# Attention loops with other entries and ends, and no idle products of TensorE in the program

## The chip, the cores and the metric

One Trainium2 chip, eight cores. Each core runs the whole network on one batch row of 512 tokens by 128 channels; the cores do not talk to each other. The metric is the time of the slowest core in device microseconds, as the median of several runs.

## The reference, cut to what matters

```
x = x + 0.5 * relu_mlp(layernorm(x))          # layer 0: 128 -> 512 -> 128
x = x + latent_attention(layernorm(x))        # layer 1: 16 heads of 64, keys and values from a latent of 32
x = x + 0.5 * relu_mlp(layernorm(x))          # layer 2: the same weights as layer 0
x = x + 0.5 * fp4_ffn(layernorm(x))           # layer 3: silu(gate) * up, both operands rounded to FP4
x = x + causal_attention(layernorm(x))        # layer 4: 16 heads of 8, probabilities times a decay table
x = x + 0.5 * fp4_ffn(layernorm(x))           # layer 5: the same weights as layer 3
```

Both attentions are causal: softmax over keys up to the query, L = 512. In layer 1 query and up-projected key weights are first multiplied with each other (`wqk`), so that scores are products of a query of 32 numbers with the latent row, and `wvo` joins value and output weights in the same way. In FP4 layers a block of 16 values is scaled by its largest magnitude, rounded to the E2M1 grid and scaled back.

## The kernel before, in words

Every engine has a program of its own, written out by hand, and semaphores join them: no scheduler decides anything. The tokens are four tiles of 128 (`T`); stages outside of the attention loops work in two halves of two tiles (`HALVES`).

**An attention loop** (`att_tensor`, `att_scalar`, `att_vector`, lines 420 to 800) handles heads in four groups of four. A group has ten units, a pair of heads five: `natural(n)` makes the masked scores of unit n in bank n % 5 (L457, mask L466), VectorE takes the negated row maxima (`top`, L731 to L737, for units 0, 1 and 2, and 3 and 4 of a pair), ScalarE the exponentials (`exps`, L625), TensorE turns the probabilities by identity (`turn_unit`, L485, five units later), ScalarE (L635) or VectorE (L748, L750) copies them out of the bank, and TensorE multiplies with the values (`values`, L513). The inverse row sums are widened by ScalarE (L645), turned (L523), and multiplied in (L769); `att_output` (L607) is the output product. Every engine runs the same steps n with its own lag. In layer 4 the decay table is multiplied in by VectorE in the copy, or, for what ScalarE copied, by GpSimd afterwards (L845).

**The entry** of an attention. Scores are products over 96 rows: high and low parts of queries and keys in rounded FP32, stacked as three bands of 32 rows. A projection (L528, L532: 512 columns) is copied by ScalarE as the high part (L659, L663), VectorE subtracts it for the low part (L777, L782), and DMAs of SyncE's queue spread both to the bands (`att_sync`, L859 to L873; `att_sync_all`, L890, L893). In layer 1 the latent row is projected with its weights repeated three times and so lies in all bands at once (L535). In layer 4 ScalarE and GpSimd then make four masked copies of the keys (`mask_keys`, L669, L834). In layer 1 the entry also holds `output_weights` (L1436, 16 small products) and, on VectorE, the last two of five steps that prepare the FP4 weights (L1358, L1361), which GpSimd goes on with (L1249 to L1253).

**Idle products.** `warm` (L186 to L188) multiplies the identity with itself into a bank that nobody reads; a product leaves two records in the trace. A table sets how many stand where: 3 and 14 ahead of the loops of layers 1 and 4, 8 ahead of layer 2, 12 between layers 3 and 4, and in layers 3 and 5 12 and 26 ahead of the first half, 7 after it, 12 ahead of the turning of the product and 6 between its halves: 125 in all.

```
WARM = dict(start=0, half=0, x=(12, 26), halves=(7, 7), product=(12, 12), second=6,
            norm=12, natural=1, relu=8, rows=(14, 3))
```

**FP4 layers** (`gated`): VectorE quantises x of a half (L986 to L1018), TensorE turns it (L242) and multiplies with gate and up (L931), ScalarE takes silu (L964), VectorE multiplies (L1036) and quantises the product, TensorE turns it (L944) and multiplies down (L954), VectorE adds the residual (L1045).

## Time and profile before

| | |
|---|---|
| median of 3 runs | 235.07 us (234.48 to 235.34) |
| the profiled execution, its own time | 234.92 us |
| its span, slowest core (core 0) | 233.2 us; 1.7 us lie around it |
| spans of the eight cores | 227.7 to 233.2 us |
| mean granted clock of TensorE by core | 0.946 to 0.978 of full speed |
| busy on core 0 | PE 193.1 us (83%), VectorE 158.6 (68%), ScalarE 120.8 (52%), GpSimd 47.3 (20%) |
| chain that ended last | PE 46%, VectorE 25%, ScalarE 14%, issue 6%, DMA 4% |
| layer 1, first projection to first residual | 24.6 to 95.7 us |
| layer 2 and the FP4 layer 3 | 95.7 to 133.8 us |
| layer 4, first projection to first residual | 137.7 to 200.9 us |
| layer 5 | 200.9 to 233.2 us |

PE is TensorE's matmuls and PEld its weight loads; DVE, ACT, POOL and SP are VectorE, ScalarE, GpSimd and SyncE; a q behind the name is that engine's queue of instructions. TensorE runs at 2.4 GHz (granted clock 1.00) or at 1.2 GHz (0.50); a figure between is a stretch that holds both. The chain is the work followed back from the last instruction to what released it. A busy share of an engine says little here: the idle products are part of PE's.

### The profile page before, as it was taken

How to read it: one execution, taken by the hardware profiler on the slowest of the kernel's cores; microseconds unless marked ns; L12 is line 12 of the kernel's file. 1: busy time of each engine (PE TensorE's matmuls, PEld its weight loads, DVE VectorE, ACT ScalarE, POOL GpSimd, SP SyncE). 2: the span in 40 equal slices, each digit the busy share in tenths (PEclk: the TensorE clock that was granted, in tenths of full speed). 3: DMA queues.
4: the chain of work that ended last, by engine and by line, in shares of the span. 5: the costliest groups of instructions: out<-in, count | busy, mean ns of one | idle time of the engine just before them, and what ended most of it. 6: DMA issues, size and time to landing. Idle time of an engine off the chain costs nothing.

```text
span 233.2 us, 4657 instructions; the slowest of 8 cores (227.7 to 233.2 us)
## 1 busy us (share of the span) xinstructions
PE 193.1 (83%) x1757; PEld 154.0 (66%) x1757; DVE 158.6 (68%) x410; ACT 120.8 (52%) x380; POOL 47.3 (20%) x65
## 2 busy tenths in 40 slices
PE   0797879987799887979997788888888897897955
PEld 0587366766587666769776667676666675875844
DVE  2216867977869781528899632688695957489980
ACT  2242337994987962148221424689696966312201
POOL 4505056000000000121100112595423222110000
PEclk9999797999999999999999799689999999999985
DMA  4652099994000000000000004500000000000001
GB/s 100 173 127 73 22 165 130 131 127 142 3 3 0 3 1 0 3 3 1 0 0 0 3 0 122 149 3 1 3 1 3 0 3 0 3 0 3 1 0 45
DMA packets 8598, 9.02 MB, mean 39 GB/s; under 512 B 1728, under 2 KB 5888, under 8 KB 8576
## 3 DMA queue, kind: packets, MB, share of 16 engines
q1 hardware_dynamic: 7088, 7.41, 17.2%
q10 hardware_dynamic: 1488, 1.31, 1.9%
q8 instruction: 14, 0.23, 0.4%
q14 instruction: 8, 0.07, 0.1%
HBM read 3.74 MB, written 0.26 MB: 17 GB/s over the span
## 4 chain that ended last, share of the span: by engine, by line
PE 46%; DVE 25%; ACT 14%; issue 6%; DMA 4%; POOL 2%; SPq 2%; POOLq 0%; ACTq 0%; DVEq 0%
PE banks L485 13%; ACT probs L625 8%; PE banks L513 8%; PE banks L457 6%; PE banks L264 4%; PE banks L954 2%; DVE nrm L226 2%; PE banks L466 2%; ACT arena L635 2%; POOL rstd L219 2%; DVE arena L986 2%; PE banks L528 2%; DVE arena L1015 2%; DVE arena L1012 2%; DVE arena L997 2%
## 5 line engine op out<-in xcount | busy, mean ns | idle before, releaser
L625 ACT ACTIVATE probs<-banks,nmax 128x256 f32<-128x256 f32 (+3 forms) x128 | 65.8, 534 | 7.1 <-DVE nmax L731 4.8
L485 PE MATMUL banks<-ident,probs 128*128 128x128 f32 x304 | 49.8, 286 | 11.3 <-ACT probs L625 9.4
L485 PEld LDWEIGHTS banks<-ident,probs 128*128 128x128 f32 x304 | 34.7, 146 | 16.9 <-ACT probs L625 13.7
L219 POOL TENSOR_TENSOR rstd<-ve,half_neg 128x2 f32<-128x2 f32 x12 | 8.3, 698 | 116.7 <-DVE ve L212 116.7
L188 PE MATMUL banks<-ident 128*128 128x128 f32 x250 | 30.0, 275 | 0.0
L188 PEld LDWEIGHTS banks<-ident 128*128 128x128 f32 x250 | 29.2, 192 | 1.0 <-issue 0.2
L625 ACT ACTIVATION_READ_ACCUMULATOR probs<-banks,nmax 128x1 f32 x128 | 27.4, 214 | 0.0
L635 ACT ACTIVATE arena<-banks 128x512 f32<-128x512 f32 x24 | 14.3, 597 | 19.4 <-PE banks L485 18.9
L734 DVE TENSOR_REDUCE nmax<-banks 128x2 f32<-128x768 f32 x16 | 15.3, 954 | 11.8 <-PE banks L466 11.6
L457 PE MATMUL banks<-stack,qpair 96*128 96x128 f32 (+2 forms) x64 | 21.1, 400 | 2.3 <-ACT probs L625 1.3
L457 PE MATMUL banks<-kst,stack 96*128 96x128 f32 (+2 forms) x64 | 21.3, 399 | 1.4 <-DMA stack<-qpair 1.3
L737 DVE TENSOR_REDUCE nmax<-banks 128x2 f32<-128x1024 f32 x16 | 19.4, 1215 | 4.3 <-PE banks L466 4.3
L466 PE MATMUL banks<-mask,ident_b 128*128 128x256 bf16 (+1 forms) x80 | 21.9, 274 | 0.0
L748 DVE COPY arena<-banks 128x512 f32<-128x512 f32 x27 | 18.2, 678 | 4.5 <-PE banks L485 4.3
L248 ACT ACTIVATE nT<-banks 128x256 f32<-128x256 f32 x12 | 4.7, 388 | 28.7 <-PE banks L242 28.6
L750 DVE TENSOR_TENSOR arena<-banks,decay 128x512 f32<-128x512 f32 (+1 forms) x29 | 17.5, 605 | 1.9 <-PE banks L485 1.6
L845 POOL TENSOR_TENSOR arena<-arena,decay 128x512 f32<-128x512 f32 x11 | 13.9, 1271 | 23.1 <-ACT arena L635 23.1
L731 DVE TENSOR_REDUCE nmax<-banks 128x2 f32<-128x512 f32 x16 | 10.9, 683 | 7.2 <-PE banks L466 7.2
L226 DVE TENSOR_SCALAR nrm<-x,mv,rstd 128x128 f32<-128x128 f32 x24 | 8.5, 456 | 8.6 <-POOL rstd L219 8.6
L466 PEld LDWEIGHTS banks<-mask,ident_b 128*128 128x128 bf16 x80 | 8.1, 101 | 9.4 <-issue 5.4
L457 PEld LDWEIGHTS banks<-stack,qpair 96*128 96x128 f32 x64 | 11.1, 206 | 4.5 <-ACT probs L625 2.1
L457 PEld LDWEIGHTS banks<-kst,stack 96*128 96x128 f32 x64 | 10.8, 197 | 4.5 <-issue 2.2
(130 smaller groups left out, 311.1 us busy)
## 6 DMA issues: line engine op xcount, KB each, us to landing
stack<-qpair SPq DMA_DIRECT2D x9, 256.0 KB, 6.9
stack<-qpair SPq DMA_DIRECT2D x6, 128.0 KB, 3.4
decay<-in_decay SPq DMA_DIRECT2D x1, 640.0 KB
kst<-split SPq DMA_DIRECT2D x3, 192.0 KB, 3.4
qpair<-split SPq DMA_DIRECT2D x3, 192.0 KB, 3.7
w<-in_L_ffn_W SPq DMA_DIRECT2D x2, 256.0 KB, 5.0
probs<-in_L_attn_Wq ACTq DMA_DIRECT2D x1, 512.0 KB, 4.5
probs<-in_L_attn_Wout ACTq DMA_DIRECT2D x2, 256.0 KB, 4.7
```

The source lines that it names most:

```text
L188: pe.matmul(k.bank[bank][:, 0:P], k.ident[:, :], k.ident[:, :], start=True, stop=True)
L457: pe.matmul(out[:, c:c + w], queries(g, j, i), keys(g, j, w), start=(h, i, c) == pieces[0], stop=False)
L466: pe.matmul(diagonal, k.ident_b[:, :], mask, start=False, stop=True).then_inc(s.nat, 1)
L485: last = pe.transpose(out[:, n * P:(n + 1) * P], k.probs[:, g % 2, 2 * (pair % 2) + h, b * P:(b + 1) * P], k.ident[:, :])
L513: last = pe.matmul(out[h * 32:(h + 1) * 32, i * P:(i + 1) * P], val, k.turned[:, g % 2, h, c:c + P], start=first, stop=final)
L625: last = act.activation(k.probs[:, g % 2, head, at:at + w], src[:, c:c + w], ACT.Exp, bias=k.nmax[:, g % 2, i, head:head + 1], accum_out=k ...
L635: act.activation(turn_places(k.turned[:, g % 2], pair % 2, v, latent), turn_source(k.bank[TURNS[m % 2]], v, latent), ACT.Copy).then_inc(s. ...
L734: dve.tensor_reduce(own[:, 2, :], k.banks[:, 1:3, P:4 * P], AX, ALU.max, negate=True)
L737: last = dve.tensor_reduce(own[:, 3, :], k.banks[:, 3:5, :], AX, ALU.max, negate=True)
L748: dve.tensor_copy(out, src).then_inc(s.by_dve, 1)
L750: dve.tensor_tensor(out, src, decay_places(k, v), ALU.mult).then_inc(s.by_dve, 1)
L845: pool.tensor_tensor(own, own, decay_places(k, v), ALU.mult).then_inc(s.dc, 1)
```

## The change

The table of idle products and the helper are gone: none is left. In the entries, the first pair of heads of layer 1 and the first group of layer 4 are projected apart, with weights repeated three times (`first_rows`, 96 by 512 products), so that their parts are written to the bands by ScalarE and VectorE without a DMA. `output_weights`, `all_values` and VectorE's last two steps on the FP4 weights move into the loop of layer 1. At the ends of the loops ScalarE takes the exponentials of the last four units ahead of its copies, the last two maxima are taken apart, the last turn has a bank of its own, the inverse comes a step earlier, and part of the output product of layer 1 stands between the turns and the values. In layer 4 unit 37 is now copied by ScalarE, with GpSimd's decay.

```diff
-WARM = dict(start=0, half=0, x=(12, 26), halves=(7, 7), product=(12, 12), second=6,
-            norm=12, natural=1, relu=8, rows=(14, 3))
...
+LAST_TOPS = (1, 2, 2, 3, 4)
+TAIL = ALL_UNITS - 4
+def turn_bank(m):
+    return 4 if m == ALL_UNITS - 1 else TURNS[m % 2]
...
     if g == NG - 1:
-        return LAST_STEP - 2
+        return LAST_STEP - 3
...
-    return m % UNITS in (1, 3, 7) and m < ALL_UNITS - 4
+    return m % UNITS in (1, 3, 7)
@@ att_tensor
+    def first_rows(w, bank):
+        pe.matmul(k.bank[bank][0:ROWS, :], w.rearrange("p a c -> p (a c)"), k.nT[:, :],
+                  start=True, stop=True).then_inc(s.first, 1)
...
-        project(0, PROJECT_BANKS[latent][0])
+        first_rows(k.wq_first[:, 0, :, :], FIRST_BANKS[0])
         latent_rows()
-        project(1, PROJECT_BANKS[latent][1])
-        output_weights()
+        first_rows(k.wq_first[:, 1, :, :], FIRST_BANKS[1])
+        for g in range(2):
+            project(g, PROJECT_BANKS[latent][g])
     else:
+        for i in range(2):
+            first_rows(k.w_first[:, i, :, :], FIRST_BANKS[i])
         project_all(k.wk5, s.pk, PROJECT_BANKS[latent][0])
...
-    warm(pe, k, 2, WARM["rows"][latent])
     for n in range(LAST_STEP):
         if n < ALL_UNITS:
             natural(n)
-        if latent and n == 1:
+        if latent and n == 2:
+            pe.wait_ge(s.ql, 1)
+            output_weights()
+        if latent and n == 3:
             all_values()
...
-        if latent and n in (LAST_STEP - 4, LAST_STEP - 3):
-            att_output(pe, k, s, latent, n - LAST_STEP + 4, range(NG - 1))
-        if n == LAST_STEP - 2:
+        if latent and n == LAST_STEP - 4:
+            att_output(pe, k, s, latent, 0, range(NG - 1))
+        if not latent and n == LAST_STEP - 2:
             values(NG - 1, 0)
-    spread(NG)
+    if latent:
+        spread(NG)
+        att_output(pe, k, s, latent, 1, range(NG - 1))
+        values(NG - 1, 0)
+    else:
+        spread(NG)
@@ att_scalar
+    def first_rows(i, own):
+        act.wait_ge(s.first, i + 1)
+        act.activation(own, k.bank[FIRST_BANKS[i]][0:ROWS, :], ACT.Copy).then_inc(s.first_h, 1)
...
     for n in range(-2, LAST_STEP):
+        if TAIL <= n < ALL_UNITS:
+            exps(n)
+        if latent and n == ALL_UNITS:
+            widen(NG - 1)
...
-        if 0 <= n < ALL_UNITS:
+        if 0 <= n < TAIL:
             exps(n)
@@ att_vector
+        first_rows(0, k.stack[:, 0, :])
         latent_rows()
-        project(1, PROJECT_BANKS[latent][1])
-        for step in range(3, 5):
-            weights(step)
+        first_rows(1, k.stack[:, 1, :])
+        for g in range(2):
+            project(g, PROJECT_BANKS[latent][g])
...
-        if n < ALL_UNITS and n % PAIR_UNITS in (0, 2, 4):
+        if n in (ALL_UNITS - 2, ALL_UNITS - 1):
+            last_top(n)
+        elif n < ALL_UNITS and n % PAIR_UNITS in (0, 2, 4):
             top(n)
+        if latent and n in (PAIR_UNITS, UNITS):
+            weights(2 + n // PAIR_UNITS)
@@ tensor program
-            warm(pe, k, 5, WARM["relu"])
             mlp_turn(pe, k, S[2], 0)
...
-                warm(pe, k, 3, WARM["x"][last])
                 for h in HALVES:
                     fp4_turn(pe, k, s, h)
                     fp4_gate_up(pe, k, s, h, before)
-                    if h == 0:
-                        warm(pe, k, 7, WARM["halves"][last])
-                warm(pe, k, 7, WARM["product"][last])
                 for h in HALVES:
                     if h == 1:
                         pe.wait_ge(s.sg, 2 * HT)
-                        warm(pe, k, 0, WARM["second"])
...
-            warm(pe, k, 2, WARM["norm"])
             for h in HALVES:
                 att_turn(pe, k, S[4], h)
```

Of VectorE's program at the entry of layer 1 (`qpair`, `kst` and `stack` are the bands and their sources, `nmax` the maxima, `wmg` the FP4 weights), before:

```order
L1356 TENSOR_TENSOR wn<-w,winv 128x1120
L777 TENSOR_TENSOR qpair<-banks,qpair 128x512
L788 TENSOR_TENSOR kst<-banks,kst 32x512
L777 TENSOR_TENSOR qpair<-banks,qpair 128x512
L1358 TENSOR_SCALAR wmg<-wn 128x1120
L1361 TENSOR_SCALAR wmg<-wmg 128x1120
L731 TENSOR_REDUCE nmax<-banks 128x2
```

and of the change:

```order
L1412 TENSOR_TENSOR wn<-w,winv 128x1120
L834 TENSOR_TENSOR stack<-banks,stack 32x512
L829 TENSOR_TENSOR kst<-banks,kst 32x512
L834 TENSOR_TENSOR stack<-banks,stack 32x512
L818 TENSOR_TENSOR qpair<-banks,qpair 128x512 x2
L763 TENSOR_REDUCE nmax<-banks 128x2
L766 TENSOR_REDUCE nmax<-banks 128x2
L767 TENSOR_REDUCE nmax<-banks 128x2
L769 TENSOR_REDUCE nmax<-banks 128x2
L763 TENSOR_REDUCE nmax<-banks 128x2
L1414 TENSOR_SCALAR wmg<-wn 128x1120
```

The two steps on `wmg` left the place ahead of the first maximum (the second now stands five units behind the first); two subtractions for the bands came in their stead.

Of ScalarE's program at the end of the loop of layer 4 (L625 and L642 exponentials, L635 and L652 copies of turned blocks, L645 and L662 the widening), before:

```order
L635 ACTIVATE arena<-banks 128x2x256 [waits l4_pv,l4_pt]
L625 ACTIVATE probs,den<-banks,nmax 128x128 [waits l4_mx]
L625 ACTIVATE probs,den<-banks,nmax 128x384
L625 ACTIVATE probs,den<-banks,nmax 128x128 [waits l4_mx]
L625 ACTIVATE probs,den<-banks,nmax 128x384
L625 ACTIVATE probs,den<-banks,nmax 128x512 [waits l4_mx] x2
L645 ACTIVATE rspread<-rden 128x16x8 [waits l4_inv]
```

and of the change:

```order
L642 ACTIVATE probs,den<-banks,nmax 128x128 [waits l4_mx]
L642 ACTIVATE probs,den<-banks,nmax 128x384
L652 ACTIVATE arena<-banks 128x2x256 [waits l4_pv,l4_pt]
L642 ACTIVATE probs,den<-banks,nmax 128x128 [waits l4_mx]
L642 ACTIVATE probs,den<-banks,nmax 128x384
L642 ACTIVATE probs,den<-banks,nmax 128x512 [waits l4_mx] x2
L652 ACTIVATE arena<-banks 128x2x256 [waits l4_pv,l4_pt]
L662 ACTIVATE rspread<-rden 128x16x8 [waits l4_inv]
```

The copy that stood ahead of the last four exponentials now stands behind the first of them, and one copy more stands behind the last.

## Rows read from the trace of the kernel before

**Rows 1.** The page: its first line and, of the costliest groups, the idle products.

```profile
span 233.2 us, 4657 instructions; the slowest of 8 cores (227.7 to 233.2 us)
...
L188 PE MATMUL banks<-ident 128*128 128x128 f32 x250 | 30.0, 275 | 0.0
```

**Rows 2.** Windows of 3 us: stretch and length, busy us of each engine, clock, DMA.

```profile
24.00:27.00 3.00, 2.48 (x4) 1.06 (x4) 2.86 (x5) 0.71 (x2) 0.00 (x0) 0.52 0.02 5
...
39.00:42.00 3.00, 2.79 (x20) 2.03 (x19) 2.86 (x6) 2.92 (x12) 0.09 (x1) 1.00 1.02 135
...
129.00:132.00 3.00, 2.23 (x10) 1.77 (x11) 2.23 (x10) 1.45 (x5) 0.58 (x1) 0.65 0.02 5
...
147.00:150.00 3.00, 2.49 (x10) 1.90 (x10) 2.47 (x5) 2.59 (x11) 1.79 (x4) 0.50 0.75 184
```

**Rows 3.** Timeline, entry of layer 1: start us, us, engine, line, tiles [idle before].

```profile
24.59 2.04 PE L528 MATMUL banks<-nT,wqk 128*128 128x512 f32 x2 [0.52 <-issue]
...
27.83 1.02 PE L528 MATMUL banks<-nT,wqk 128*128 128x512 f32 x2
...
30.13 0.73 DVE L1358 TENSOR_SCALAR wmg<-wn 128x1120 uint32<-128x1120 uint32 x1
...
31.99 0.50 PE L457 MATMUL banks<-kst,stack 96*128 96x256 f32 x2 [1.26 <-DMA stack<-qpair]
...
32.65 0.69 DVE L731 TENSOR_REDUCE nmax<-banks 128x2 f32<-128x512 f32 x1 [1.01 <-PE banks L466]
```

**Rows 4.** Timeline, end of the loop of layer 1.

```profile
84.37 0.60 ACT L635 ACTIVATE arena<-banks 128x512 f32<-128x512 f32 x1 [1.47 <-PE banks L485]
...
92.72 0.65 PE L523 MATMUL banks<-ident,rspread 128*128 128x128 f32 x4 [1.20 <-ACT rspread L645]
```

**Rows 5.** Timeline, MLP of layer 2; ahead of it the same product in layer 0.

```profile
8.60 6.29 PE L264 MATMUL banks<-nT,w 128*128 128x256 f32 x16
...
95.66 0.71 PE L607 MATMUL banks<-wvo,yT 128*128 128x128 f32 x4
...
98.64 0.44 PE L242 MATMUL banks<-ident,nrm 128*128 128x128 f32 x2 [0.48 <-DVE nrm L226]
...
99.70 1.97 PE L264 MATMUL banks<-nT,w 128*128 128x256 f32 x8 [0.62 <-ACT nT L248]
```

**Rows 6.** Timeline, FP4 stages of layers 3 and 5.

```profile
129.71 1.33 PE L944 MATMUL banks<-ident,arena 128*128 128x128 f32 x6 [2.71 <-DVE arena L1018]
...
207.83 2.63 PE L931 MATMUL banks<-wgu,nT 128*128 128x352 f32 x8 [0.47 <-ACT nT L248]
...
212.67 0.94 DVE L1036 TENSOR_TENSOR arena<-arena,banks 128x352 f32<-128x352 f32 x2
...
220.29 1.60 PE L954 MATMUL banks<-wdn,arena 128*128 128x128 f32 x12 [0.20 <-ACT arena L973]
...
227.51 2.93 PE L954 MATMUL banks<-wdn,arena 128*128 128x128 f32 x12
```

**Rows 7.** Timeline, entry of layer 4.

```profile
133.59 2.84 PE L188 MATMUL banks<-ident 128*128 128x128 f32 x24
...
137.69 1.10 PE L532 MATMUL banks<-nT,wk 128*128 128x512 f32 x2 [0.56 <-ACT nT L248]
...
142.78 1.34 ACT L669 ACTIVATE stack<-kst,hmask 96x512 fp32r<-96x512 f32 x2 [1.42 <-DMA kst<-split]
...
145.32 0.69 DVE L731 TENSOR_REDUCE nmax<-banks 128x2 f32<-128x512 f32 x1 [4.31 <-PE banks L466]
```

**Rows 8.** Timeline, end of the loop of layer 4.

```profile
191.74 0.60 ACT L635 ACTIVATE arena<-banks 128x512 f32<-128x512 f32 x1 [2.06 <-PE banks L485]
...
192.04 1.22 DVE L737 TENSOR_REDUCE nmax<-banks 128x2 f32<-128x1024 f32 x1 [1.25 <-PE banks L466]
...
192.41 1.27 POOL L845 TENSOR_TENSOR arena<-arena,decay 128x512 f32<-128x512 f32 x1 [2.97 <-ACT arena L635]
...
198.04 1.52 PE L513 MATMUL banks<-arena,v 128*32 128x128 f32 x48
```

More of the change, by code:

```diff
@@ L114, in __init__ @@
         self.out = sem(f"l{i}_out")
+        self.first = sem(f"l{i}_first")
+        self.first_h = sem(f"l{i}_first_h")
+        self.first_l = sem(f"l{i}_first_l")
         self.qst = [sem(f"l{i}_qst{j}") for j in range(2)] if i == 1 else None
@@ L119, in __init__ @@
         if i != 1:
-            self.kin = [sem(f"l{i}_kin{j}") for j in range(2)]
-            self.qin = [sem(f"l{i}_qin{j}") for j in range(2)]
+            self.kin = sem(f"l{i}_kin")
+            self.qin = sem(f"l{i}_qin")
             self.kz = sem(f"l{i}_kz")
@@ L177, in wait @@
         eng.wait_ge(sem, count)
-WARM = dict(start=0, half=0, x=(12, 26), halves=(7, 7), product=(12, 12), second=6,
-            norm=12, natural=1, relu=8, rows=(14, 3))
-def warm(pe, k, bank, times):
-    for _ in range(times):
-        pe.matmul(k.bank[bank][:, 0:P], k.ident[:, :], k.ident[:, :], start=True, stop=True)
 def ln_stats(dve, k, s, a):
@@ L449, in natural @@
             pe.wait_ge(s.qst_second, 48)
-        if latent and n == 3:
-            pe.wait_ge(k.act_w, 1)
         wait(pe, s.ex, n - PAIR_UNITS + 1)
@@ L566, in att_tensor @@
             pe.wait_ge(s.ql, 1 if g == 2 else 3)
+            if g == 2:
+                pe.wait_ge(k.act_w, 1)
             project(g, VALUES)
@@ L655, in project @@
         act.wait_ge(s.q, g + 1)
-        wait(act, s.qst[g % 2], 48 * (g // 2))
         if g == 2:
             act.wait_ge(s.qst_second, 48)
+        if g == 3:
+            act.wait_ge(s.qst[1], 48)
         act.activation(k.qpair[:, 2 * (g % 2), :], k.bank[bank][:, :], ACT.Copy).then_inc(s.qh, 1)
@@ L714, in att_scalar @@
                 copy_spread(g + 1)
-        if 0 <= n < ALL_UNITS:
+        if 0 <= n < TAIL:
             exps(n)
         if latent and n == 0:
+            before_values()
+        if latent and n == 1:
             all_values()
-    widen(NG - 1)
+    if not latent:
+        widen(NG - 1)
     copy_spread(NG if latent else 1)
@@ L738, in top, with last_top @@
         last.then_inc(s.mx, 1)
+    def last_top(n):
+        h = n - (ALL_UNITS - 2)
+        dve.wait_ge(s.nat, n + 1)
+        last = dve.tensor_reduce(k.nmax[:, (NG - 1) % 2, T - 1, G - 2 + h:G - 1 + h], k.bank[3 + h], AX, ALU.max,
+                                 negate=True)
+        last.then_inc(s.mx, 1)
     def copy_turned(m):
@@ L772, in project @@
         dve.wait_ge(s.qh, g + 1)
-        wait(dve, s.qst[g % 2], 48 * (g // 2))
         if g == 2:
             dve.wait_ge(s.qst_second, 48)
+        if g == 3:
+            dve.wait_ge(s.qst[1], 48)
         c = 2 * (g % 2)
@@ L788, in latent_rows, with first_rows @@
         dve.tensor_tensor(lo, k.bank[LATENT_BANK][64:96, :], lo.bitcast(F32), ALU.subtract).then_inc(s.kl, 1)
+    def first_rows(i, lo):
+        dve.wait_ge(s.first_h, i + 1)
+        rows = slice(LD, 2 * LD) if latent or i else slice(2 * LD, ROWS)
+        dve.tensor_tensor(lo[rows], k.bank[FIRST_BANKS[i]][rows, :], lo[rows].bitcast(F32),
+                          ALU.subtract).then_inc(s.first_l, 1)
     if latent:
@@ L792, in att_vector @@
             weights(step)
-        project(0, PROJECT_BANKS[latent][0])
+        first_rows(0, k.stack[:, 0, :])
         latent_rows()
-        project(1, PROJECT_BANKS[latent][1])
-        for step in range(3, 5):
-            weights(step)
-    else:
+        first_rows(1, k.stack[:, 1, :])
+        for g in range(2):
+            project(g, PROJECT_BANKS[latent][g])
+    else:
+        first_rows(0, k.kst[:, 0, :])
+        first_rows(1, k.qpair[:, 0, :])
         project_all(0, s.kh, s.kl, PROJECT_BANKS[latent][0])
@@ L879, in att_sync_all @@
 def att_sync_all(sp, k, s):
[L883 to L893 removed]
+    for dst, i, high_rows, low_row, hi, lo, done in (
+            (k.kst, 0, (0, 32), 64, s.kh, s.kl, s.kin), (k.qpair, 2, (0, 64), 32, s.qh, s.ql, s.qin)):
+        sp.wait_ge(hi, 1)
+        for r in high_rows:
+            sp.dma_start(dst[r:r + LD, 1:, :].bitcast(F32), k.split[LD:P, i, :].bitcast(F32))\
               .then_inc(done, 16)
+        sp.wait_ge(lo, 1)
+        sp.dma_start(dst[low_row:low_row + LD, 1:, :].bitcast(F32), k.split[LD:P, i + 1, :].bitcast(F32))\
+          .then_inc(done, 16)
 def unit_x(a):
@@ L1407, in _ @@
             pe.wait_ge(made, 1)
-            warm(pe, k, 0, WARM["start"])
             def score_weights(odd):
@@ L1440, in _ @@
             att_turn(pe, k, S[1], 0)
-            warm(pe, k, 2, WARM["half"])
             att_turn(pe, k, S[1], 1)
```

88 lines of the change are left out of this document (44 added, 44 removed).

## The prediction

> **What bounds the kernel now.** I read the page first. 233.2 us is the span of the slowest of eight cores that do the same work, and the fastest needs 227.7; the costliest groups show 250 records of idle products, 30.0 us of PE's busy time [rows 1]. PE's 83% is therefore no measure of need. The chain of waits changes its engine by stage: in the loops PE, ScalarE and VectorE in turn, in the FP4 layers VectorE almost alone. So each stage is read for what ends last in it.
>
> The windows give the clock. It stands at 1.00 in the middle of the loops and at or near 0.50 where the first projection begins (0.52), after the FP4 layer (0.65) and early in the loop of layer 4 (0.50), all with the idle products in place [rows 2]. Ahead of the second place PE had stood still for 2.71 us [rows 6]. The price of the low clock is seen on equal forms: two records of 512 columns take 2.04 us low and 1.02 us high [rows 3], twelve records of the down product 2.93 and 1.60 us [rows 6].
>
> **The change, part by part.** Times are of core 0; minus is a gain.
>
> *Entry of layer 1.* Before, the first scores wait for a DMA (1.26 us of it seen) until 31.99, and the first maximum starts at 32.65 [rows 3]. Now PE makes three products of 96 rows and two projections from 24.59 on. If the clock rises where it does now, their ends are about 26.6, 28.0, 28.9, 29.8 and 30.6, the last three one high-clock step of 0.87 apart. But VectorE has five subtractions ahead of the first maximum, about the 0.69 of that maximum over the same 512 columns each [rows 3], and each behind a ScalarE copy of 0.60 [rows 4]; the last one starts some 0.7 after its projection ends, so the maximum starts at about 32.0: -0.65. Where the low clock lasts over all three first products (1.84 instead of 0.87 for the third, and half a step more for the fourth) it starts at 33.2: +0.55. Three DMAs on SyncE's queue are gone, and nobody waits for the place they free. Term: +0.2.
>
> *Moved into the loop.* VectorE's two steps on the FP4 weights (0.73 for the first, the second is alike) stood in an idle stretch: the first maximum had 1.01 idle before it [rows 3]. In the loop they meet a VectorE that is busy 2.86 of 3 us [rows 2]. Bounds: 0, if the slack takes both, and +1.5. Against it stands that units 0 to 2 now have their scores at once, so that the second maximum can follow the first directly. GpSimd's three steps behind these start some 10 us later, and are needed only 60 us on: nothing. `output_weights` and `all_values` fall where PE is ahead of ScalarE: nothing. Term: +0.4, nearer the low end because of those early scores.
>
> *End of loop 1.* ScalarE's copy at 84.37 waited 1.47 for PE, with unit 37's exponentials queued behind it; later PE waits 1.20 for the widened sums [rows 4]. The new order removes both waits, and 0.7 of the first is lost again on the last maxima, which are next to be late. PE then has one output product of 12 records in line that used to fill gaps: from 1.47 + 1.20 some 1.2 is left (bounds 0.7 and 1.9). Term: -1.2.
>
> *Layer 2, no 8 idle products.* They filled the time from 96.37, where the last output product ends, to 98.64, when the norm is ready: a gap of 2.27 us, 0.44 of work, 0.62 idle [rows 5]. The nearest row is the 2.71 gap, behind which the clock was low. The hidden product is on the path (1.97 for 8 records); in layer 0 16 records took 6.29, most of them cold, 3.15 for 8, and the ratio of the down product gives 3.6 [rows 5, 6]. So 0 if the clock holds, +1.2 to +1.6 if it falls once, and another +1.7 if it is still low in the second product (16 records, 16/12 of the 1.33 difference above). Term: +1.5. Here the Trainium skill (TensorE: Matmul & The Clock Gate, section "Why this matters for your kernels") speaks for no loss: it asks only that gaps between bursts of matmuls stay short, and by it this gap would pass; the term would be 0 and the sum below 234.5. The trace does not agree: behind a gap only 0.44 longer the clock was low.
>
> *FP4 layers.* Gate and up of a half take 2.63 at the high clock [rows 6], some 4.8 low. In layer 5 they start at 207.83, and VectorE needs them for its product at 212.67: 4.84 later, tile by tile, so the low clock costs at most 0.2. Turning and down product of the first half are needed only a whole quantisation later. The cover is VectorE's chain; were it gone, each half would pay 2.3. The second half is behind a wait of PE anyway: in layer 5 the down product already runs low (2.93), which stays; in layer 3 one of its parts was still partly high (1.33 for the turn, clock 0.65), and loses 0.4. Idle products that delayed real ones (12 ahead of x) return at most 0.1. Term: +0.6.
>
> *Entry of layer 4.* The 12 idle products ran to 136.4, and the first projection starts at 137.69 [rows 7]. Without them it starts no earlier on core 0 (the norm sets it), but low: PE stands idle for over 2 us. With a high clock the new entry would be worth 1.6: no DMA, and two projections, masks (1.34) and five copies in line until the first maximum, at 143.7 instead of 145.32 [rows 7]. With the first two products low, 2.0 more than now, the maximum stays where it is, since ScalarE's masks queue behind the second one's copy; if the low clock lasts longer, +0.4. On cores where the idle products themselves ran low they held the norm's turn back, by up to 0.8 (estimate: 2.84 doubled, less the wait): a gain there. Term: 0.
>
> *End of loop 4.* ScalarE's copy at 191.74 waited 2.06 with the exponentials behind it; the maximum of the last two units takes 1.22 in one and is now two, so that exponentials end 0.85 earlier, half of 1.22 plus what the copy frees [rows 8]. Unit 37's decay moves to GpSimd (1.27 [rows 8]) and ends before the last turned block. The last values start at 198.04 behind the last copy; they keep that lead. Bounds -0.4 and -1.5. Term: -0.95.
>
> Sum: 0.2 + 0.4 - 1.2 + 1.5 + 0.6 + 0 - 0.95 = +0.55, from the profiled execution's 234.92 (233.2 and 1.7 around it, 0.15 under the median) 235.5. The time is that of the slowest of eight, and where one draws several times per core whether the clock falls, the slowest draws high: I add 0.4 to the median's side, an estimate against a spread of 5.5 us between cores [rows 1]. **Forecast: 236.0 us**, no change within what a measurement of this kernel tells (0.5%, 1.2 us). Gains at the ends and losses of clock pay for each other.
>
> **Rivals.** (1) *The clock holds in layer 2 and the ends give all.* For it: the gap is shorter than 2.71, and the skill's rule above. Against: next to no work stands between the gap and the hidden product. Then -1.5 for the MLP, and the selection of slow draws falls away with half a microsecond, and loop 1 takes the moved steps for nothing: 233.4. (2) *Slower: the low clock lasts over a second stretch.* In layer 2 it covers the second product too (+1.7), at layer 4's entry a second stretch comes (+0.4), and PE's early low stretch in the loop (0.50 from 147 [rows 2]) gets a little longer (+0.5): 238.6. It decides if the clock does not rise between the two products of layer 2. For it: at layer 1's entry it stayed low over unbroken projections, and layer 2 has breaks; against it: the product after the hidden one starts over 3 us later. (3) *The moved steps and the copies choke VectorE and ScalarE in loop 1*: all of 1.5 and +0.55 at the entry: 237.5, slower as well. (4) *The loops gain*: PE no longer stands idle ahead of the loop of layer 4, and its low stretch (two, of 0.5 price each per 1 us of PE work, some 1.0 to 2.0 in all) is gone: 234.4.
>
> **How the numbers follow.** Forecast case 0.46, its own range 234.4 to 237.5: 0.27 of it within 0.5% (up to 236.2), 0.17 above, 0.02 below 233.9. Rival 1 0.18, mostly faster (0.15). Rival 2 0.18, slower. Rival 3 0.08, slower. Rival 4 0.10, half and half. Together faster 0.22, same 0.35, slower 0.43. The range 232.9 to 239.4 takes in rival 1 with the larger bounds of the loop ends, and rival 2 with the MLP's upper bound.
>
> **What would show it.** No records of idle products. First maximum of layer 1 7.4 to 8.7 us after the first projection (now 8.1), of layer 4 7.2 to 8.0 (now 7.6). The hidden product of layer 2 over 3 us and the clock there near 0.5 on most cores: if it is 2.0, rival 1. From the last exponential of loop 1 to the first residual 8.0 instead of 8.5; the exponentials of loop 4 end 0.85 sooner counted from its first maximum. Layer 5 from residual to residual unchanged in VectorE's chain. A VectorE in loop 1 that shows no idle time ahead of maxima would mean rival 3; a second product of layer 2 over 3 us, rival 2. It is wrong as a whole if gate and up come to lie on the path.

## The result, and the profile after

The changed kernel took 233.65 us against 235.2 of the kernel before: ratio 0.9929, 95% interval 0.9900 to 0.9957. Some executions, whatever the kernel, show a lower clock on one die or both and take up to 4% longer: the ratios leave them out, the two times above include one each, and the profiles of experiments 9 and 15 are of that kind. Two later comparisons of the same two kernels gave 0.9964 [0.991, 1.0019] and 0.9999 [0.9971, 1.0027]. Weighted by their intervals the three make about 0.9965, a gain of 0.8 us, less than the 1.2 us that the prediction holds a measurement of this kernel to tell. The intervals of the first and the third do not touch, so a difference of some 0.7% between two separate comparisons is not shown by them alone.

The forecast was 236.0, a loss of 0.8 us; the first comparison shows a gain clear of its interval, the three together "no change". But the terms behind the forecast were wrong by more than the sum, and that is what the traces show.

The head of the page of the changed kernel, and the clock of its slowest core in windows (columns as in [rows 2]):

```profile
span 231.9 us, 4180 instructions; the slowest of 8 cores (226.7 to 231.9 us)
## 1 busy us (share of the span) xinstructions
PE 178.0 (77%) x1515; PEld 132.8 (57%) x1515; DVE 159.3 (69%) x415; ACT 124.3 (54%) x389; POOL 48.6 (21%) x66
```

```profile
24.00:27.00 3.00, 3.00 (x5) 1.10 (x4) 2.86 (x5) 0.60 (x2) 0.00 (x0) 0.50 0.00 0
...
96.00:99.00 3.00, 2.51 (x6) 2.09 (x7) 1.30 (x9) 0.77 (x3) 1.57 (x3) 0.50 0.00 0
99.00:102.00 3.00, 2.50 (x9) 1.72 (x9) 0.00 (x0) 1.53 (x5) 0.00 (x0) 0.50 0.00 0
102.00:105.00 3.00, 3.00 (x15) 3.00 (x15) 0.00 (x1) 0.00 (x0) 0.00 (x0) 0.50 0.00 0
...
138.00:141.00 3.00, 2.44 (x4) 0.96 (x4) 0.00 (x0) 0.65 (x2) 0.00 (x0) 0.50 0.00 0
141.00:144.00 3.00, 3.00 (x5) 1.20 (x4) 1.37 (x2) 1.89 (x4) 1.52 (x3) 0.59 0.01 3
144.00:147.00 3.00, 3.00 (x22) 2.26 (x20) 2.09 (x4) 2.39 (x8) 0.00 (x0) 1.00 0.28 83
147.00:150.00 3.00, 1.85 (x13) 1.25 (x11) 2.92 (x5) 2.59 (x13) 0.29 (x2) 1.00 1.03 244
```

15 us of PE's busy time have gone, and the span of the slowest core is 1.3 us shorter (1.2 in the times of the two profiled executions). The first projection starts at the low clock, as before. In the MLP of layer 2 the clock is at 0.50 (96 to 105 us). The loop of layer 4, which stood at 0.50 from 147 us [rows 2], is at 1.00 there.

Where the time went is read by stage, from marks that both programs have: first projection of layer 1, its first maximum, the end of its last exponential, first residual, and so on. "Slowest" is core 0 before and core 5 after; medians are taken stage by stage over the eight cores; the last column is the profile of the third comparison (experiment 13).

| stage, us | slowest before | slowest after | median before | after | after, third |
|---|---|---|---|---|---|
| start to first projection of layer 1 | 24.59 | 23.62 | 24.14 | 22.27 | 22.60 |
| first projection to first maximum | 8.06 | 7.48 | 8.07 | 7.44 | 7.40 |
| to last exponential | 54.56 | 54.16 | 53.82 | 54.28 | 55.13 |
| to first residual (end of loop 1) | 8.51 | 7.23 | 8.51 | 7.23 | 7.23 |
| MLP, to its first residual | 8.96 | 12.52 | 8.96 | 12.03 | 10.31 |
| to first projection of layer 4 | 33.01 | 33.71 | 33.15 | 33.71 | 33.47 |
| to first maximum | 7.63 | 7.29 | 7.60 | 7.27 | 7.27 |
| to last exponential | 50.17 | 48.27 | 49.39 | 48.11 | 48.12 |
| to first residual | 5.44 | 5.44 | 5.43 | 5.43 | 5.44 |
| layer 5 | 32.23 | 32.22 | 31.56 | 31.99 | 32.21 |

**The start**, which has no term in the prediction. The second half of the norm ahead of layer 1, timeline of VectorE and GpSimd, before:

```profile
21.72 1.86 DVE L226 TENSOR_SCALAR nrm<-x,mv,rstd 128x128 f32<-128x128 f32 x2 [0.81 <-POOL rstd L219]
...
21.63 1.80 POOL L1237 MEMSET v<- 128x2048 f32 x1
```

and after, VectorE and GpSimd:

```profile
22.00 0.60 DVE L219 TENSOR_SCALAR nrm<-x,mv,rstd 128x128 f32<-128x128 f32 x2 [0.81 <-POOL rstd L212]
...
21.93 0.23 POOL L1290 TENSOR_SCALAR_AFFINE_SELECT hm<-hm 128x16 f32<-128x16 f32 x1
```

The same two instructions took 1.86 us while GpSimd cleared `v5` (the memset), and 0.60 otherwise. The change also carries this move of the memset, from the setup to behind the FP4 weights; neither the part on the change nor the prediction has it. The Trainium skill (SBUF — State Buffer, section "Who interferes with whom") says that a tensor_scalar in a two-port mode and a GpSimd instruction exclude each other for a whole instruction; the trace agrees: VectorE's pair started 0.09 us after the memset and ended 0.15 us after it (23.58 and 23.43). In which mode the pair ran, the trace does not show.

**The MLP of layer 2**, timeline of PE on the slowest core:

```profile
91.73 1.40 PE L623 MATMUL banks<-wvo,yT 128*128 128x128 f32 x8
95.40 0.47 PE L235 MATMUL banks<-ident,nrm 128*128 128x128 f32 x2 [2.27 <-DVE nrm L219]
96.49 3.75 PE L257 MATMUL banks<-nT,w 128*128 128x256 f32 x8 [0.62 <-ACT nT L241]
100.04 0.63 PE L235 MATMUL banks<-ident,nrm 128*128 128x128 f32 x2
101.18 3.79 PE L267 MATMUL banks<-w,arena 128*128 128x128 f32 x16 [0.50 <-ACT arena L276]
```

The gap ahead of the first turn is the 2.27 us foreseen. The hidden product takes 3.75 instead of 1.97 [rows 5], and the second product, in line behind it, is still low: 3.79, where the filled gap gives 2.05 (experiment 4). On another core of the third comparison's profile the clock rises in between:

```profile
94.84 3.22 PE L257 MATMUL banks<-nT,w 128*128 128x256 f32 x8 [0.62 <-ACT nT L241]
...
99.00 2.05 PE L267 MATMUL banks<-w,arena 128*128 128x128 f32 x16 [0.50 <-ACT arena L276]
```

**The entry of layer 4 and the end of its loop**, timeline of PE, then of VectorE:

```profile
137.45 0.69 PE L235 MATMUL banks<-ident,nrm 128*128 128x128 f32 x2 [2.51 <-DVE nrm L219]
138.71 3.70 PE L546 MATMUL banks<-nT,w_first 128*96 128x512 f32 x4 [0.56 <-ACT nT L241]
142.20 1.65 PE L531 MATMUL banks<-nT,wk 128*128 128x512 f32 x2
...
145.35 0.48 PE L456 MATMUL banks<-stack,qpair 96*128 96x256 f32 x2
```

```profile
188.58 0.96 DVE L766 TENSOR_REDUCE nmax<-banks 128x2 f32<-128x768 f32 x1 [1.28 <-PE banks L465]
...
190.97 1.45 DVE L776 TENSOR_REDUCE nmax<-banks 128x1 f32<-128x512 f32 x2 [0.50 <-PE banks L465]
```

The two early products run at the low clock (3.70; at the high clock 1.93, experiment 12); the scores follow the projections with no wait for a DMA. Of the last maxima, 1.22 in one [rows 8], two stand now, 1.45 together.

**Gate and up of the first half** in layers 3 and 5, timeline of PE:

```profile
112.25 4.33 PE L981 MATMUL banks<-wgu,nT 128*128 128x352 f32 x8 [0.91 <-ACT nT L241]
...
206.67 5.06 PE L981 MATMUL banks<-wgu,nT 128*128 128x352 f32 x8 [0.47 <-ACT nT L241]
```

### The profile page after: what moved, and what is told of

The parts are those of the page before. It is cut to its first block, busy times and chain, and to the rows that moved or that the text cites. A ratio compares the mean times of both kernels' runs of the same rounds, so it can differ in the third digit from the quotient of the medians.

```text
span 231.9 us, 4180 instructions; the slowest of 8 cores (226.7 to 231.9 us)
## 1 busy us (share of the span) xinstructions
PE 178.0 (77%) x1515; PEld 132.8 (57%) x1515; DVE 159.3 (69%) x415; ACT 124.3 (54%) x389; POOL 48.6 (21%) x66
## 4 chain that ended last, share of the span: by engine, by line
PE 47%; DVE 30%; ACT 12%; issue 5%; DMA 4%; POOL 2%; SPq 0%; ACTq 0%; DVEq 0%
PE banks L484 10%; PE banks L512 8%; ACT probs L642 7%; PE banks L456 5%; PE banks L257 4%; PE banks L546 3%; POOL rstd L212 2%; PE banks L1004 2%; PE banks L267 2%; PE banks L981 2%; DVE arena L1036 2%; DVE arena L1065 2%; DVE arena L1062 2%; DVE nrm L219 2%; DVE arena L1047 2%
## 5 line engine op out<-in xcount | busy, mean ns | idle before, releaser
L642 ACT ACTIVATE probs<-banks,nmax 128x256 f32<-128x256 f32 (+3 forms) x128 | 66.0, 535 | 3.5 <-DVE nmax L767 1.7
L484 PE MATMUL banks<-ident,probs 128*128 128x128 f32 x304 | 47.5, 278 | 12.2 <-ACT probs L642 7.9
L484 PEld LDWEIGHTS banks<-ident,probs 128*128 128x128 f32 x304 | 33.2, 141 | 17.3 <-ACT probs L642 11.8
L642 ACT ACTIVATION_READ_ACCUMULATOR probs<-banks,nmax 128x1 f32 x128 | 27.4, 214 | 0.0
L652 ACT ACTIVATE arena<-banks 128x512 f32<-128x512 f32 x25 | 15.0, 598 | 13.3 <-PE banks L484 12.8
L456 PE MATMUL banks<-stack,qpair 96*128 96x128 f32 (+2 forms) x64 | 19.8, 378 | 1.3 <-ACT probs L642 1.3
L769 DVE TENSOR_REDUCE nmax<-banks 128x2 f32<-128x1024 f32 x14 | 17.0, 1216 | 3.4 <-PE banks L465 3.4
L981 PE MATMUL banks<-wgu,nT 128*128 128x352 f32 x32 | 14.6, 617 | 2.9 <-DVE arena L1086 1.6
L235 PE MATMUL banks<-ident,nrm 128*128 128x128 f32 x16 | 4.6, 386 | 13.1 <-DVE nrm L219 13.1
L994 PE MATMUL banks<-ident,arena 128*128 128x128 f32 (+1 forms) x24 | 5.7, 406 | 11.2 <-DVE arena L1068 11.2
L219 DVE TENSOR_SCALAR nrm<-x,mv,rstd 128x128 f32<-128x128 f32 x24 | 7.2, 343 | 8.6 <-POOL rstd L212 8.6
L276 ACT ACTIVATE arena<-banks,b 128x256 f32<-128x256 f32 x16 | 6.7, 471 | 11.1 <-PE banks L257 11.0
L257 PE MATMUL banks<-nT,w 128*128 128x256 f32 x32 | 12.1, 553 | 0.6 <-ACT nT L241 0.6
```

The lines of the kernel that those rows point to most:

```text
L257: last = pe.matmul(out, k.w1[:, c * P:(c + 1) * P], k.nT[:, cols_of(a)], start=True, stop=True)
L456: pe.matmul(out[:, c:c + w], queries(g, j, i), keys(g, j, w), start=(h, i, c) == pieces[0], stop=False)
L484: last = pe.transpose(out[:, n * P:(n + 1) * P], k.probs[:, g % 2, 2 * (pair % 2) + h, b * P:(b + 1) * P], k.ident[:, :])
L642: last = act.activation(k.probs[:, g % 2, head, at:at + w], src[:, c:c + w], ACT.Exp, bias=k.nmax[:, g % 2, i, head:head + 1], accum_out=k ...
L769: last = dve.tensor_reduce(own[:, 3, :], k.banks[:, 3:5, :], AX, ALU.max, negate=True)
L981: last = pe.matmul(k.bank[2 * n + i][:, 0:FI], k.nT[:, t * P:(t + 1) * P], k.wgu[:, i, :], start=True, stop=True)
```

## The experiments

Each is timed against the kernel before and read by the stages above, by the medians over eight cores where nothing else is said. Experiments 1 to 4 were timed side by side, and so were 5 to 8, 9 to 11 and 12 to 15. Where the changed kernel was not timed beside one, it stands with its 0.9965 over three comparisons; such differences of ratios carry the doubt of some 0.7% named above.

**1. The memset alone.** In the kernel before:

```diff
-            pool.memset(k.v5[:, :, :, :], 0.0)
...
             round_weights()
+            pool.memset(k.v5[:, :, :, :], 0.0).then_inc(by_pool, 1)
```

> The kernel before, with GpSimd's memset of v5 alone moved behind its rounding of the FP4 weights, as in the change. Theory A (the memset ran beside VectorE's norm of the second half and held it up, 1.86 us instead of 0.60): the first projection of layer 1 starts 1.25 us earlier in every core and the time falls by 1.2 to 1.4 us, to 0.994 to 0.995 of before. Rival (the earlier start in the changed kernel came from loads or from an execution that began well): the projection starts as before and the ratio is 1.000, within 0.002.

231.54 us, ratio 0.9899 [0.9854, 0.9945], below the 0.994 expected. Timeline of VectorE:

```profile
19.79 0.60 DVE L226 TENSOR_SCALAR nrm<-x,mv,rstd 128x128 f32<-128x128 f32 x2 [0.81 <-POOL rstd L219]
```

L226 takes 0.60, and the first projection starts at 22.62 instead of 24.14, 1.5 us earlier; all other stages but the loop of layer 4 are as before within 0.3. That one line moved by itself measured more than the whole change. The ratio says 2.4 us, 0.9 more than the start. What the rest is, the one profile doesn't settle: the loop of layer 4 takes 48.3 us on some cores and up to 50.3 on others, before and here, and more of them were short here (median 48.4 instead of 49.4).

**2. The idle products alone.** In the kernel before all 125 are gone:

```diff
-WARM = dict(start=0, half=0, x=(12, 26), halves=(7, 7), product=(12, 12), second=6,
-            norm=12, natural=1, relu=8, rows=(14, 3))
+WARM = {'start': 0, 'half': 0, 'x': (0, 0), 'halves': (0, 0), 'product': (0, 0), 'second': 0, 'norm': 0, 'natural': 1, 'relu': 0, 'rows': (0, 0)}
```

> The kernel before with all 125 idle products taken out and nothing else changed. Theory A (removal costs in layer 2 alone, about 3 us, and up to 0.7 us at the FP4 layers): slower by 2.5 to 4.5 us, ratio 1.011 to 1.019; the loop of layer 4 as before or worse, since its entry has the DMA wait. Rival B (the removal itself also frees the loop of layer 4 from its low clock, 1.3 us): slower by 1 to 2.5 us. Rival C (the idle products were worth little): within 0.5 us.

238.58 us, ratio 1.0159 [1.0106, 1.0212], as theory A has it, though with less in layer 2 than it said. MLP 10.64 (from 8.96), layer 3 33.69 (33.15), entry of layer 4 8.94 (7.60), its loop 50.65 (49.39): the old structure pays for each gap, and its loop gets slower, not faster.

**3. The structure alone.** The changed kernel with all 125 back in their places, here the table and two of the places:

```diff
+WARM = dict(x=(12, 26), halves=(7, 7), product=(12, 12), second=(6, 6), norm=12, relu=8, rows=(14, 3))
...
+    warm(pe, k, 4, WARM["rows"][latent])
     for n in range(LAST_STEP):
...
+            warm(pe, k, 5, WARM["relu"])
             mlp_turn(pe, k, S[2], 0)
```

> The changed kernel with all 125 idle products back at their places (the ones ahead of the loops into bank 4). Theory A: the MLP of layer 2 gets its 3 us back, layer 4's first maximum comes 1 us sooner, and the time is 3 to 4.5 us under the changed kernel, ratio to before 0.974 to 0.982. Rival (idle products cost what they give, since removal freed the loop of layer 4): the loop of layer 4 takes 49.5 us again on the slow cores and the ratio is 0.985 to 0.990.

230.35 us, ratio 0.9831 [0.9792, 0.987], just above the 0.982 expected and below the rival's 0.985. MLP 8.96, layer 3 33.05, loop of layer 4 47.32 on every core (47.3 to 47.4). The windows of its slowest core show no low stretch early in that loop:

```profile
144.00:147.00 3.00, 2.66 (x18) 1.75 (x16) 2.29 (x4) 1.29 (x6) 1.20 (x3) 1.00 1.02 231
147.00:150.00 3.00, 2.20 (x20) 1.98 (x19) 2.29 (x4) 2.92 (x12) 3.00 (x6) 1.00 0.03 8
```

Against experiment 1, timed beside it, the new entries and ends alone bring 0.7%, which the intervals of 0.4% either way leave barely clear; taking the idle products out of it costs 1.3%, almost the 1.6% of the old structure. Only the first maximum of layer 4 is late, 8.06 us after its projection (7.27 after the change): the 14 products ahead of the loop are in the way.

**4. The gap ahead of layer 2.** The changed kernel with its 8 idle products alone:

```diff
+WARM = dict(x=(0, 0), halves=(0, 0), product=(0, 0), second=(0, 0), norm=0, relu=8, rows=(0, 0))
...
+            warm(pe, k, 5, WARM["relu"])
             mlp_turn(pe, k, S[2], 0)
```

> The changed kernel with the 8 idle products ahead of layer 2 alone. Theory A: layer 2 takes 8.97 us from residual to residual again instead of 12.0, everything else as in the changed kernel: 3 us under it, ratio to before 0.980 to 0.983. Rival (the clock falls later instead, in the second product or at the FP4 weights' turns): at most 1.5 us under the changed kernel, ratio 0.987 or more.

230.79 us, ratio 0.9851 [0.9811, 0.989], between theory A's range and the rival's, with the MLP as theory A has it. Timeline of PE, slowest core:

```profile
93.88 1.95 PE L191 MATMUL banks<-ident 128*128 128x128 f32 x16
96.31 0.44 PE L243 MATMUL banks<-ident,nrm 128*128 128x128 f32 x2 [0.48 <-DVE nrm L227]
97.37 1.97 PE L265 MATMUL banks<-nT,w 128*128 128x256 f32 x8 [0.62 <-ACT nT L249]
...
100.27 2.05 PE L275 MATMUL banks<-w,arena 128*128 128x128 f32 x16 [0.71 <-ACT arena L284]
```

Both products are back at the high clock, the MLP at 8.96 on all eight cores: 2.7 us of time by the ratios, for 1.95 us of idle work in a gap.

**5. The memset back.** The changed kernel with the opposite of experiment 1.

> The changed kernel with GpSimd's memset of v5 back beside the norm of layer 1. Theory A (the memset held VectorE up by 1.25 us): first projection 1.25 us later, 1.0 to 1.5 us over the changed kernel, ratio to before 0.997 to 1.001. Rival (the memset alone moved the old kernel by 2.3 us only through the phases of the clock): the changed kernel's time within 0.5 us.

235.56 us, ratio 1.0067 [1.0035, 1.0098], above the 0.997 to 1.001 expected. Timelines of VectorE and GpSimd:

```profile
20.18 1.86 DVE L219 TENSOR_SCALAR nrm<-x,mv,rstd 128x128 f32<-128x128 f32 x2 [0.81 <-POOL rstd L212]
...
20.08 1.81 POOL L1290 MEMSET v<- 128x2048 f32 x1
```

The norm's pair takes 1.86 again, the first projection starts at 24.10, and the first maximum 1.5 to 1.8 us later than in the two profiles of the changed kernel. The ratio says 2.4 us over that kernel, more than the traces account for, as in experiment 1. Without the memset's move the change is a loss, of 0.7%, on the side where the prediction had it.

**6. The moved steps.** VectorE's last two steps on the FP4 weights back ahead of the loop:

```diff
         for g in range(2):
             project(g, PROJECT_BANKS[latent][g])
+        for step in range(3, 5):
+            weights(step)
...
-        if latent and n in (PAIR_UNITS, UNITS):
-            weights(2 + n // PAIR_UNITS)
```

> The changed kernel with VectorE's last two steps on the FP4 weights back ahead of the loop of layer 1. Theory A (the steps cost up to 1.5 us inside the loop, where VectorE is busy, and ahead of it they push the first maximum back by 1.5 us, since the subtractions now end late): from the first projection to the last exponential the same 61.7 us within 0.5 us, ratio to before 0.991 to 0.995. Rival (VectorE in the loop is the bound, the start is not): 1 to 2 us under the changed kernel.

Ratio 0.9979 [0.9945, 1.0013], that of the changed kernel within the intervals, though above the 0.995 expected. The first maximum comes 8.84 after the projection instead of 7.44, and the loop takes 53.09 instead of 54.28: VectorE pays 1.4 us in the one place or 1.2 in the other.

**7. The gaps ahead of layers 2 and 4.** 8 and 12 idle products back.

> The changed kernel with the 8 idle products ahead of layer 2 and the 12 between layers 3 and 4, none ahead of the loops. Theory A (at layer 4's entry the low clock costs): first maximum 6.0 to 6.4 us after the first projection instead of 7.3, the loop 47.3 to 48.3, 1 us under the kernel with 8 alone, ratio to before 0.977 to 0.982. Rival (what the entry gains the loop loses, as ScalarE and VectorE set it): the two together stay 55.4 us and the ratio stays 0.985.

230.11 us, ratio 0.9846 [0.979, 0.9903], no lower than experiment 4's, where 0.7% less was to come: a miss. The stages did their part (MLP 8.97, first maximum of layer 4 5.57 after its projection instead of 7.27, loop 48.27). The two were not timed side by side, and their intervals leave room for 0.7%; experiment 15 prices the second gap by itself.

**8. Exponentials behind the copies again.** In the changed kernel:

```diff
-TAIL = ALL_UNITS - 4
+TAIL = ALL_UNITS
```

> The changed kernel with the exponentials of the last four units behind ScalarE's copies again, as before; all else of the ends stays. Theory A: both loops' last exponentials come 0.7 to 0.9 us later, 1.4 to 1.8 us over the changed kernel, ratio to before 0.998 to 1.002. Rival (the copies that now stand behind are as late, so the order is worth little; the gain at the ends came from PE's order): under 0.6 us over the changed kernel.

Ratio 1.0039 [1.0014, 1.0064], above the 1.002 expected, though the 1.7 us over the changed kernel's 0.9965 are those expected. The last exponential of layer 1 comes 1.7 us later (loop 56.01 instead of 54.28; 0.9 against the third profile's 55.13) and then 0.4 is returned, that of layer 4 1.0 later: ScalarE's new order is worth some 1.3 and 1.0 us.

**9. The changed kernel again**, without an edit.

> The changed kernel itself, with no edit, beside the kernel before and the two others of this call, so that single steps can be read against it within one call. Theory A (the parts found so far are additive): its ratio is 0.993 to 0.997, since the earlier experiments on these chips stand at 0.985 for the change with 8 idle products ahead of layer 2. Its profile shows the MLP of layer 2 at 11 to 13 us in the median core. Rival: the 12.0 us of the MLP in the first profile were a draw, and 10.5 us (as in three variants that kept that gap) is the usual value; then the low clock covers the first product of layer 2 alone in most cores.

Ratio 0.9964 [0.991, 1.0019], as theory A has it. In its profile four cores needed 238.2 to 239.7 us and four 229.6 to 231.6; on these four the MLP took 12.7 us. Experiment 13 and the count behind it answer the question.

**10. The FP4 layers.** Their idle products alone back.

> The changed kernel with the idle products of the FP4 layers alone put back (12 and 26 ahead of x, 7, 12 and 6 within). Theory A: they bought 0.4 to 1.0 us over both layers, as the prediction's +0.6 for their removal said, so the ratio lies 0.002 to 0.004 below that of the changed kernel; layer 3 returns from 33.7 to 33.0 us, and the MLP of layer 2 stays as long as in the changed kernel. Rival: VectorE's chain hides the low clock in the FP4 layers altogether, and the 0.6 us seen in layer 3 come from its last gap, ahead of layer 4; then the ratio is that of the changed kernel within 0.001.

Ratio 0.9893 [0.9821, 0.9965], 0.7% under experiment 9 beside it where 0.2 to 0.4 was expected, the intervals wide. Layer 3 33.17 instead of 33.71, layer 5 31.81 instead of 31.99 to 32.21: 0.7 to 0.9 us in the trace.

**11 and 12. All but those ahead of the loops**, run twice.

```diff
+WARM = dict(x=(12, 26), halves=(7, 7), product=(12, 12), second=(6, 6), norm=12, relu=8, rows=(0, 0))
```

> The changed kernel with every set of idle products put back except those ahead of the two attention loops (3 and 14). Theory A: the 14 ahead of the loop of layer 4 held its first scores back (first maximum 8.06 us after the first projection with them, 5.57 without them when the 12 ahead of the projection were there), so this version is faster than the one with all 125: ratio 0.977 to 0.983, layer 3 at 33.0 us, first maximum of layer 4 5.5 to 5.8 us after its first projection, MLP 9.0 us. Rival: the loop of layer 4 gives the early start back, as from first projection to last exponential the versions differed by 1.6 us but their ratios by nothing; then it is 0.983 to 0.986, the same as with the 8 and 12 alone.

> The changed kernel with all idle products back but those ahead of the two loops, again, since it had no ratio of its own so far. Theory A (each gap ahead of a product on the path is worth filling, those ahead of the loops are not): ratio 0.975 to 0.983, slowest core's span under 229. Rival (the draw of one profile): 0.983 to 0.987, no better than with 8 and 12 alone.

The first has no ratio; its profile shows the stages as expected (MLP 8.97, first maximum of layer 4 5.57) and a slowest core of 226.7 us. The second: 228.74 us, ratio 0.9759 [0.9709, 0.9809], slowest core 226.2: 2.4% under the kernel before and the changed one (experiment 13, beside it), the fastest version found. Timeline of PE ahead of layer 4, slowest core:

```profile
130.78 3.92 PE L191 MATMUL banks<-ident 128*128 128x128 f32 x24
134.54 0.60 PE L243 MATMUL banks<-ident,nrm 128*128 128x128 f32 x4
135.76 1.93 PE L554 MATMUL banks<-nT,w_first 128*96 128x512 f32 x4 [0.62 <-ACT nT L249]
...
140.05 0.49 PE L464 MATMUL banks<-stack,qpair 96*128 96x256 f32 x2
```

First maximum 5.57 after the projection. Against experiment 3 that is 2.5 us for leaving the 14 out; the loop gives 0.9 back (48.22 against 47.32), 1.6 us are left. The two were not timed side by side, and the 3 ahead of layer 1 are out as well.

**13. The changed kernel a third time**, without an edit.

> The changed kernel itself, no edit, beside the three others. Theory A: ratio 0.992 to 0.998, as in its two comparisons so far. Its profile settles whether the MLP of layer 2 takes some 12 us in the median core, with both products at the low clock, or 10.5 as in three variants: if 12, rival 2 of the prediction had the right mechanism in layer 2.

Ratio 0.9999 [0.9971, 1.0027]; MLP 10.31 by the median, 12.7 on three cores. So how long the MLP takes is a draw, core by core, and the 12.03 of the first profile was one. Over the 48 cores of six profiles that have this gap (the changed kernel's first and third, experiments 5, 6, 8 and 10) the MLP took 9.0 us on 2, 10.1 to 10.6 on 25, 11.1 to 11.7 on 4 and 12.5 to 12.7 on 17. In each of the six the slowest core was one of the 17.

**14. The 14 products out of the old structure.**

```diff
-WARM = dict(start=0, half=0, x=(12, 26), halves=(7, 7), product=(12, 12), second=6,
-            norm=12, natural=1, relu=8, rows=(14, 3))
+WARM = {'start': 0, 'half': 0, 'x': (12, 26), 'halves': (7, 7), 'product': (12, 12), 'second': 6, 'norm': 12, 'natural': 1, 'relu': 8, 'rows': (0, 3)}
```

> The kernel before without the 14 idle products ahead of the loop of layer 4, all others kept. Theory A (it is the new entry that frees that loop of its low stretch, not the absence of the 14): the low stretch at 143 to 154 us stays, from first maximum to last exponential 49 to 51 us, ratio 0.998 to 1.004. Rival (the 14 had held back or spoiled it): the stretch goes, some 48 us for the loop, ratio 0.990 to 0.996.

Ratio 1.0073 [1.0045, 1.0101], slower than theory A's 1.004 and the rival's; loop 51.09, as long as theory A has it. Windows of its slowest core, all within the entry and the loop of layer 4:

```profile
141.00:144.00 3.00, 0.75 (x7) 0.56 (x5) 1.05 (x2) 1.28 (x6) 0.00 (x0) 1.00 0.34 85
144.00:147.00 3.00, 1.20 (x7) 0.95 (x8) 0.53 (x1) 1.33 (x2) 1.52 (x3) 0.89 0.61 174
147.00:150.00 3.00, 2.96 (x11) 1.75 (x10) 2.17 (x4) 1.71 (x7) 0.63 (x2) 0.50 1.06 236
150.00:153.00 3.00, 2.61 (x12) 2.41 (x13) 1.73 (x3) 1.92 (x8) 3.00 (x6) 0.50 0.14 32
153.00:156.00 3.00, 3.00 (x15) 2.49 (x14) 1.89 (x3) 2.18 (x7) 3.00 (x7) 0.50 0.00 0
```

In the old entry PE waits for DMAs and masks (busy 1.95 of 6 us), and the loop then begins at the low clock for 9 us. The 14 had stood in part of that wait. The new entry has no such wait (3.00 of 3.00 in the rows after the change), and its loop begins at 1.00.

**15. The gap ahead of layer 4 alone.** 12 idle products back.

> The changed kernel with the 12 idle products between layers 3 and 4 alone put back. Theory A (they keep the first two projections of layer 4 at the high clock, and the first maximum follows): first maximum 5.6 us after the first projection instead of 7.3, MLP of layer 2 still 12; ratio 0.003 to 0.007 below that of the changed kernel in this call. Rival (the loop gives the early start back, since a later wait is set by something else): first maximum at 5.6 too, but loop longer by over 1 us, ratio within 0.002 of the changed kernel's.

Ratio 0.992 [0.9891, 0.995], 0.8% under experiment 13 beside it, where 0.3 to 0.7 was expected. First maximum 5.57 instead of 7.27 on all cores, loop as in the changed kernel (48.22): the 1.7 us stay, less 0.1 to 0.4 in the stage ahead (33.83 instead of 33.71 and 33.47).

## Why the prediction was wrong, step by step

The steps that failed are a memset left out of the account, which turned the sign, and the sizes put on the MLP of layer 2 and on the loops. Slowest core against slowest core the change is -1.2 us, and the terms summed to +0.55, with the +0.4 for the slowest draw +0.95. The difference of 2.2 us is made of these:

- **A step left out: GpSimd's memset.** Not named at all, so priced at nothing; 1.5 us by the medians (1.0 between the two slowest), 1.0% of the time in experiment 1 and 1.0% in experiment 5. This alone puts the change on the side of a gain. The row of L226 with 1.86 us for two records that take 0.60 elsewhere stood in the trace of before, beside the memset's 1.80.
- **Entry of layer 1, +0.2.** -0.6: the case "if the clock rises where it does now" came (-0.65 was its number). Whether the low clock outlasts the third product was a choice between two, and the middle was taken.
- **Moved steps, +0.4.** Too low: 1.2 in the loop and 1.4 in their old place, so against that place nothing (experiment 6). The stage shows +0.5 to +1.3 by the medians and -0.4 between the two slowest cores, but it also holds ScalarE's new order. Without that order the loop takes 56.01 (experiment 8) against 53.82 before: the rest of the change costs it 2.2, and what the 1.0 beyond the moved steps is, no experiment tells. With the entry, first projection to last exponential is 61.9 before, 61.7 and 62.5 after, where +0.6 was said. Rival 3's sign did not come: VectorE still stood idle 7.9 us ahead of the loop's maxima, 9.1 before (32 to 84 us, slowest cores). Its price of 1.5 in the loop was nearer to the 1.2 than the term.
- **End of loop 1, -1.2.** The tail alone shrank by 1.28, where 0.5 was forecast for it; that this is the size of the whole term is luck. What experiment 8 shows, ScalarE's order, lies ahead of the tail: 0.9 to 1.7 us there, and without it the tail is even shorter (6.8 against 7.23). So the ends brought more than the term, and the loop lost more than its own. The tail's 1.28 comes from the other edits there (the inverse, the widening, PE's order), which no experiment separates.
- **MLP of layer 2, +1.5.** The mechanism (the clock falls in the gap of 2.27 us) is shown by experiment 4, and +1.5 is what half of the cores pay. The size for the metric was wrong: 17 of 48 cores pay 3.5 to 3.8, and one of them was the slowest core in all six profiles. 3.6 stood where 1.5 and 0.4 for the draw were put: 1.7 us too little. That was rival 2's mechanism in this layer. Its reason against (the next product starts over 3 us later) did not hold. Why one core draws 9.0 and another 12.7 stays open. Rival 1, the clock holding, came on 2 cores of 48; the Trainium skill's rule (TensorE: Matmul & The Clock Gate, "Why this matters for your kernels") that only gaps between bursts need be short gave a loss of 0 here; on 46 of 48 cores the clock fell, and the runs decide.
- **FP4 layers, +0.6.** +0.7 on the slowest core; 0.7 to 0.9 in experiment 10's traces. VectorE's chain covers gate and up at 4.33 and 5.06 us instead of 2.63, as said: from layer 2's last residual to layer 3's first it is 19.4 us before and after. What is lost is in the last turning and down product (3.87 us from residual to residual before, 4.33 after) and the norm behind them.
- **Entry of layer 4, 0.** -0.3, as foreseen: two products low (3.70) pay for the DMA.
- **End of loop 4, -0.95.** From first maximum to last exponential -1.3 by the medians, -1.9 on the slowest core. 1.0 of it is ScalarE's order (experiment 8). The rest, 0.3 and 0.9, is rival 4, which had a chance of 0.10: the low stretch early in the loop is gone, since PE no longer stands idle ahead of it. Experiments 2 and 14 show that removing products alone makes that loop longer; in experiment 3 all products are back and the stretch stays away, and up to there only the entry of layer 4 differs from before.

Between the two slowest cores the gains were put 3.9 us too low (start 1.0, layer 1 1.7, layer 4 1.3) and the loss in layer 2 1.7 us. On that loss 8 idle products in one gap decide: with them the same structure is at 0.985.

The measured 233.65 lies near rival 1's 233.4, but not for its reason: the clock it wanted to hold fell on 46 of 48 cores. Two sums of the prediction are slightly off as well: 16/12 of 1.33 is 1.8, not 1.7 (1.74 measured), and rival 1's own steps lead from 236.0 to 233.6.

## What to carry to other kernels

List every instruction that a diff moves on every engine, setup ones too, before pricing any: the one left out here measured 1.0%, more than the whole change. Where a hidden cost is a draw per core and the metric is the slowest of eight, price the upper case, not the common one. Idle products are worth judging gap by gap: those ahead of a product on the path pay (8 ahead of layer 2: 2.7 us; 12 ahead of layer 4: 1.9 us), those ahead of a loop that follows its projections directly cost here (14: 1.6 us), while ahead of the old loop, which waits for DMAs, they paid (experiment 14: 0.7%).

## What the runs showed of the hardware that was not expected

- Behind one and the same gap of 2.27 us TensorE's clock was at 2.4 GHz, fell for one product, or stayed at 1.2 GHz through two (MLP of 9.0, 10.1 to 10.6, or 12.5 to 12.7 us; 4 of 48 cores lay between, at 11.1 to 11.7), on cores with the same program.
- A GpSimd memset of 128 by 2048 (1.80 us) stretched two VectorE instructions on other data from 0.60 to 1.86 us. In the trace this shows as a long instruction, not as a wait, so the chain that ended last names VectorE's instruction there and not the memset.
- An entry in which PE is busy 1.95 of 6 us was followed by 9 us at 1.2 GHz, though PE was busy 2.6 to 3.0 of every 3 us in them (experiment 14).
